# Reordered projections at the start, and a weight load on another DMA queue in the output stage

**Trace summary.** One profiled execution on the slowest core, in us unless ns is written; L12 is line 12 of the kernel. 1 busy time (PEld: TensorE's weight loads), 2 busy tenths in 40 slices (PEclk: granted clock), 3 DMA queues, 4 the chain that ended last, 5 costly groups with the idle time before them and its releaser, 6 DMA issues. The chain is left out here.

```text
span 1905.7 us, 29646 instructions; the slowest of 8 cores (1842.3 to 1905.7 us)
## 1 busy us (share of the span) xinstructions
PE 1548.1 (81%) x9096; PEld 887.0 (47%) x9096; DVE 724.7 (38%) x1527; ACT 541.5 (28%) x901; POOL 101.7 (5%) x117
## 2 busy tenths in 40 slices
PE   0441558999999898999999998999178989898989
PEld 0110223444444343444444443444067878787878
DVE  0232232544543546646646645544012122222212
ACT  3223236446346244344344234335000000000000
POOL 1100010001100100000000000000000000000000
PEclk9966778999999899999999999999589999999999
DMA  9959553426615857257357256000836564756462
GB/s 168 159 123 106 48 80 91 72 87 108 117 65 63 163 95 122 73 94 111 83 95 127 67 73 86 20 7 9 209 105 135 131 135 108 155 126 138 117 148 73
DMA packets 350391, 194.94 MB, mean 102 GB/s; under 512 B 240163, under 2 KB 338468, under 8 KB 343844
## 3 DMA queue, kind: packets, MB, share of 16 engines
q0 software_dynamic: 139040, 92.29, 29.4%
q1 hardware_dynamic: 190756, 80.31, 21.4%
q10 hardware_dynamic: 20448, 20.46, 3.2%
HBM read 177.28 MB, written 32.51 MB: 110 GB/s over the span
## 5 line engine op out<-in xcount | busy, mean ns | idle before, releaser
L624 ACT ACTIVATE et<-pC,bias 128x512 bf16<-128x512 f32 (+3 forms) x240 | 149.9, 625 | 601.9 <-PE pC L611 601.5
L661 PE MATMUL pF<-et,onms 128*128 128x512 bf16 (+3 forms) x640 | 225.3, 354 | 19.4 <-ACT et L624 13.0
L975 PE MATMUL pA<-woc,oTh 128*128 128x256 bf16 x896 | 119.3, 290 | 96.4 <-DVE osl L1005 55.8
L518 PE MATMUL pB<-xnT,wslv 128*128 128x512 bf16 x480 | 116.4, 398 | 90.5 <-DVE prawk L533 90.5
L518 PE MATMUL pA<-xnT,wslk 128*128 128x512 bf16 x480 | 115.8, 396 | 66.1 <-DMA xnT<-xnn 66.0
L635 DVE TENSOR_TENSOR et<-et,trim 128x128 bf16<-128x128 bf16 x256 | 57.0, 225 | 274.6 <-ACT et L624 270.9
L1002 DVE TENSOR_TENSOR osl<-pA,xsl 128x256 f32<-128x256 f32 x64 | 27.2, 425 | 320.4 <-PE pA L982 171.2
L975 PEld LDWEIGHTS pA<-woc,oTh 128*128 128x128 bf16 x896 | 91.2, 103 | 114.8 <-issue 100.3
L663 PE MATMUL pG<-et,vh 128*128 128x512 bf16 (+3 forms) x384 | 138.1, 363 | 0.0
L624 ACT ACTIVATE et<-pD,bias 128x512 bf16<-128x512 f32 (+3 forms) x208 | 130.8, 629 | 3.3 <-PE pD L611 2.7
L611 PE MATMUL pC<-qTh,kTh 128*128 128x512 bf16 (+3 forms) x240 | 84.5, 352 | 56.2 <-ACT et L624 56.2
(11 more groups left out here) (106 smaller groups left out, 1989.1 us busy)
## 6 DMA issues: line engine op xcount, KB each, us to landing
xst<-wf POOLq DMA_DIRECT2D x32, 1024.0 KB, 6.6
xst<-x POOLq DMA_DIRECT2D x16, 1024.0 KB, 16.4
woc<-wo POOLq DMA_DIRECT2D x16, 1024.0 KB, 12.6
wtc<-wtT_scr SPq DMA_DIRECT2D x16, 1024.0 KB, 6.4
xsl<-x SPq DMA_DIRECT2D x128, 128.0 KB, 3.5
y<-osl ACTq DMA_DIRECT2D x128, 128.0 KB, 3.3
wslq<-wq POOLq DMA_DIRECT2D x16, 512.0 KB, 8.7
wslk<-wk POOLq DMA_DIRECT2D x16, 512.0 KB, 10.3
```

The costliest lines, as they stand in the source:

```text
L518: e.matmul(pp[:, 0:CW], wsl[:, it * 128:(it + 1) * 128], bass.AP(xnT, it * S + c * CW, [[NT * S, 128], [1, CW]]), start=(it == 0), stop=False)
L624: e.activation(out=et[slot][:, col0:CW], in_=pc_[:, col0:CW], func=AF.Exp, scale=INV_SQRT_D, bias=bias3[:, :]).then_inc(sems["ac"], 1)
L661: e.matmul(pF[:, col0:CW], onm[:, :], et[slot][:, col0:CW], start=(kt == 0), stop=(kt == nkt - 1))
L975: e.matmul(pp[:, 0:W2], lh, woc[ecb][:, it * W2:(it + 1) * W2], start=(it == 0), stop=False)
```

**Old kernel.**

| what | value |
|---|---|
| two timed runs | 1892.2 us and 2131.41 us |
| profiled execution | 1907.22 us |
| its span on the slowest core | 1905.7 us |
| spans of the 8 cores | 1842.3 to 1905.7 us |
| TensorE busy | 1548.1 us, 81% |
| VectorE busy | 724.7 us, 38% |
| ScalarE busy | 541.5 us, 28% |
| DMA read and written | 177.28 MB and 32.51 MB |

**Computes.**

```python
def reference(x, wq, wk, wv, wo, weight, bias):
    xn = layernorm(x)                                  # x: [8, 2048, 2048]
    q, k, v = xn @ wq, xn @ wk, xn @ wv                # 16 heads of 128
    q, k = rope(q), rope(k)
    attn = softmax(causal(q @ k.T / sqrt(128)))
    out = (attn @ v) @ wo
    scale = mean(abs(weight))
    w_t = clip(round(weight / scale), -1, 1) * scale   # ternary weights
    return x + out + (xn @ w_t.T + bias)
```

**Change tried.** In the first block the first chunk of head 1's projections is planned before the normalization tiles of the next chunk, not after; the same holds for the next two chunks. In the output stage the loads of the first two strips' weights and of the first two tiles of x are planned before the oTh loads; all wtc loads go to the scalar queue instead of the sync queue; and a tile's xnT products come before its oTh products, whose waits follow them.

```diff
@@ heads 0 and 1 @@
             p0(0)
+            p1(0)
             b0(0)
-            p1(0)
             p0(1)
             t = a0(0)
+            p1(1)
             b0(1)
-            p1(1)
             p0(2)
             t()
             t = a0(1)
+            p1(2)
             b0(2)
-            p1(2)
             p0(3)
...
@@ output stage: weights and first x tiles, now ahead of the oTh loads @@
-            wtc_ld = dma("sync", wcp,
+            wtc_ld = dma("scalar", wcp,
...
         if chunks:
             plan_ph2_weights(0)
+            plan_ph2_weights(1)
+        xsl_pre = {}
+        for tb in range(2 if do_ph2 else 0):
+            xsl_pre[tb] = dma("sync", "xs%d" % tb,
...
-            if idx + 1 < len(chunks):
+            if idx + 1 < len(chunks) and idx + 1 not in wld:
                 plan_ph2_weights(idx + 1)
...
@@ output stage: a tile on TensorE @@
+                        e.wait_ge(sems[wcp], wtc_ld)
+                        e.wait_ge(sems["bias"], bias_v)
+                        if dv_gate:
+                            e.wait_ge(sems["dv"], dv_gate)
+                        for it in range(NT):
+                            e.matmul(pp[:, 0:W2],
+                                     bass.AP(xnT, it * S + tt * 128, [[NT * S, 128], [1, 128]]),
+                                     wtc[ecb][:, it * W2:(it + 1) * W2],
+                                     start=(it == 0), stop=False)
                         e.wait_ge(sems[wop], woc_ld)
-                        e.wait_ge(sems[wcp], wtc_ld)
                         if half == 0:
                             for s_, v_ in zip(OTH0, oTh0_ld):
                                 e.wait_ge(sems[s_], v_)
                         else:
                             e.wait_ge(sems["oth1"], oTh1_ld)
-                        e.wait_ge(sems["bias"], bias_v)
-                        if dv_gate:
-                            e.wait_ge(sems["dv"], dv_gate)
...
-                            e.matmul(pp[:, 0:W2], lh,
-                                     woc[ecb][:, it * W2:(it + 1) * W2], start=(it == 0), stop=False)
-                        for it in range(NT - 1):
-                            e.matmul(pp[:, 0:W2],
-                                     bass.AP(xnT, it * S + tt * 128, [[NT * S, 128], [1, 128]]),
-                                     wtc[ecb][:, it * W2:(it + 1) * W2],
-                                     start=False, stop=False)
-                        e.matmul(pp[:, 0:W2],
-                                 bass.AP(xnT, (NT - 1) * S + tt * 128, [[NT * S, 128], [1, 128]]),
-                                 wtc[ecb][:, (NT - 1) * W2:NT * W2],
-                                 start=False, stop=True).then_inc(sems["pe"], 1)
+                            mm = e.matmul(pp[:, 0:W2], lh,
+                                          woc[ecb][:, it * W2:(it + 1) * W2],
+                                          start=False, stop=(it == NT - 1))
+                            if it == NT - 1:
+                                mm.then_inc(sems["pe"], 1)
```

More of the change, by code:

```diff
@@ L885, in build_nc, with plan_ph2_weights @@
         osl_st = [0, 0]
+        chunks = [(half, ec) for half in range(2 if do_ph2 else 0) for ec in range(NEC)]
+        wld = {}
+        def plan_ph2_weights(idx):
+            half, ec = chunks[idx]
+            ecb = idx % 2
+            wop = "wo%d" % ecb
+            wcp = "wc%d" % ecb
+            first = idx < 2
+            woc_ld = dma("gpsimd", wop,
+                         (lambda ec=ec, ecb=ecb: (woc[ecb][:, :],
+                          bass.AP(wo_d.tensor, ec * W2, [[E, 128], [E * 128, NT], [1, W2]]),
+                          False)),
+                         extra_waits=(ph2_finals if first else []) +
+                                     [("pe", woc_used_pe[ecb])])
+            wtc_ld = dma("scalar", wcp,
+                         (lambda ec=ec, ecb=ecb: (wtc[ecb][:, :],
+                          bass.AP(wtT_d.tensor, ec * W2, [[E, 128], [128 * E, NT], [1, W2]]),
+                          False)),
+                         extra_waits=(ph2_finals if first else
+                                      [("sw0", sw_final[0]), ("sw1", sw_final[1])]) +
+                                     [("pe", wtc_used_pe[ecb])])
+            wld[idx] = (woc_ld, wtc_ld)
+        if chunks:
+            plan_ph2_weights(0)
+            plan_ph2_weights(1)
+        xsl_pre = {}
+        for tb in range(2 if do_ph2 else 0):
+            xsl_pre[tb] = dma("sync", "xs%d" % tb,
+                              (lambda tb=tb: (xsl[tb][:, :],
+                               bass.AP(x_d.tensor, tb * 128 * E, [[E, 128], [1, W2]]),
+                               False)),
+                              extra_waits=ph2_finals)
         if do_ph2:
@@ L947, in build_nc @@
                     xsl_first = (half == 0 and ec == 0 and ti < 2)
[L948 to L953, removed]
+                    if xsl_first:
+                        xsl_ld = xsl_pre[tb]
+                    else:
+                        xsl_ld = dma("sync", xsp,
+                                     (lambda tt=tt, tb=tb, ec=ec: (xsl[tb][:, :],
+                                      bass.AP(x_d.tensor, tt * 128 * E + ec * W2, [[E, 128], [1, W2]]),
+                                      False)),
+                                     extra_waits=[("dv", xsl_used_dv[tb])])
                     @on("tensor")
```

**Effect.** Run time went up by 2.6%.

The changed kernel is slower: 1.0258 times the kernel before, 95% interval [1.0198, 1.0318]; whether by more than 2% the interval leaves open. The median of its timed runs is 1957.22 us (12 runs, lowest 1938.31) against 1911.5 us (10 runs, lowest 1887.89). Both medians hold some runs in which one die ran at a lower clock; the ratio leaves these out. The profiled execution took 1956.34 us.

A forecast was written before the change was run, and what follows sets the result against it. TensorE was taken to bound the output stage within a strip, with waits for x between strips. -48 + 5 + 20 = -23 from about 1900 gave 1877 us, range 1848 to 1908.

The forecast's parts named there:

- -48 for the strips of the output stage: Output stage: wtc on the scalar queue lets x come early; 80% of 59.7 us over 14 strips is gained.
- +5 for that stage's start: Output stage's start: the first y store leaves later, as two wtc loads now precede the fourteen oTh loads; +5 us.
- +20 for the first stage: First stage: head 1's projections ahead of normalization make VectorE reach it later; about 20 us lost over three rounds.
- I count on 80%, because the y stores now stand behind wtc: Output-stage strips: of 59.7 us lost waiting for x, 80% comes back, the rest going to y stores queued behind wtc.
- the strips' limit of eight tiles at 3.49 us: Output stage: TensorE limits a strip to eight tiles, 27.92 us, against 32.18 us taken before the change.
- the x wait: Output-stage strips: each waits for a tile of x behind the next strip's wtc load on the sync queue, losing 4.26 us.
- the strongest way to the other side: Whole kernel: y stores behind wtc leave only 20 us gained, first stage costs 25, start 10, giving 1915 us.
- 10.4 us in the first round and half of that in each of the next two: First stage: VectorE starts normalization later by three groups of about 3.45 us, then about half that in two rounds.
- The earlier xn products gained nothing there: Output stage's start: their earlier start is lost, since four tiles fit in front of the first y store anyway.

**Why the prediction was wrong.**

The prediction was 1877 us, from about 1900; the kernel became 1.0258 [1.0198, 1.0318] times as long, with a median of 1957.22 us. Its three terms were -48 for the strips of the output stage, +5 for that stage's start and +20 for the first stage. Measured, as means over the eight cores, they were +16.6, +8.5 and +27.0, together 52.1 us.

The output stage works in strips. Each strip loads two weights of 1 MB, woc and wtc, and stores eight tiles y, which VectorE puts into two buffers (osl) in turn. The change moved the wtc loads from the sync queue to the scalar queue, which also takes the y stores.

**The main cause.** The first stage's new order costs 27.0 us, and the output stage, which was to pay for it, lost 16.6 us, most of it because the y stores of each strip now wait behind the 1 MB load of wtc on the scalar queue. With wtc alone put back on the sync queue, the part from the first y store on fell from 520.3 to 507.5 us (503.7 before the change), and the way to that store from 67.7 to 60.7 us (59.2); with the old order of the first stage alone, the first block fell from 1336.0 to 1304.2 us and the ratio to before was 1.0078 [1.0023, 1.0132].

**The step that failed: "I count on 80%, because the y stores now stand behind wtc".** The queueing was seen, and priced at 20% of the gain. It took all of it and more. By the trace that price would have held for a wtc that lands as fast as on the sync queue, in 6.4 us: a y store goes out about 5 us into the strip, and the buffer that it frees is wanted about 6 us after that. But wtc took 14.4 us on the scalar queue, so the first y store of a strip landed 11 to 13 us after its issue; with two osl buffers VectorE, and then TensorE, stood still at the third and fifth tile. In the strips after the stage's start TensorE waited 56.9 us for VectorE's additions on the slowest core, where it had waited 42.6 us before the change. VectorE's own waits turned from x (112.5 us, and 36.7 for y) to y (171.5 us). By themselves they are no measure of the loss: with woc held back until wtc had landed VectorE still waited 180.7 us for y, while TensorE waited only 7.8 us for VectorE in the strips.

**Why wtc was slow.** It had lost its place, not its queue. Before, the sync queue sent wtc 0.43 us ahead of woc; the scalar queue has to issue the old strip's last y store first, which waits for VectorE, and sent wtc 1.41 us behind woc. Up to 1459 us, 4.9 us after its issue, wtc had the DMA engines almost to itself before the change; after it the two loads moved the same number of packets, 939 each, from 1456 to 1462 us. With wtc on the scalar queue and woc held back until the strip's first tile was done, wtc landed in 8.5 us and the part from the first y store on took 451.7 us: 52.0 less than before, where the prediction had -48. With wtc on the sync queue but 0.80 us behind woc, it landed in 13.0 us and that part took 606.7 us. The forecast gave wtc no landing time on its new queue. In the trace of before the two issue times are less than half a microsecond apart, and the runs show that the landing time hangs on which of them is first.

The Trainium skill, in "DMA: Bandwidth & Descriptors", section "Issuing engines are not separate DMA queues", says that transfers started by the scalar, sync or gpsimd engine run on the same 16 DMA engines and interleave, so that another issuing engine saves issue time only. The traces agree: the landing time of wtc went with its place before or behind woc, 6.4 to 8.5 against 13.0 to 14.4 us, on either queue.

**The buffer depth turns lateness into time.** With four osl buffers in place of two, and wtc as late as in the changed kernel (14.1 us), a strip took 27.95 us and the kernel 0.9836 [0.9686, 0.9987] of the time before. So the strips' limit of eight tiles at 3.49 us was read rightly, and taking the x wait away was worth what was forecast; it came back as a wait for y. The prediction named y stores behind wtc as the strongest way to the other side, at 1915 us. Its prices there for the first stage and the start, 25 and 10 us, were close to the 27.0 and 8.5 measured, but it let the strips keep 20 us of the gain, and they lost 16.6.

**The first stage: the order right, the clock left out.** The new order puts three projection groups of head 1 ahead of the normalization. The forecast was 10.4 us in the first round and half of that in each of the next two, 20 in all, since VectorE reaches the normalization later. On core 0 its first row of the first round came 10.5 us later (timeline of VectorE, before and then after):

```profile
80.13 1.35 DVE L285 TENSOR_SCALAR xnn<-xst,mv,rstd 128x2048 bf16<-128x2048 f32 x1 [0.79 <-ACT rstd L278]
```

```profile
90.61 1.35 DVE L285 TENSOR_SCALAR xnn<-xst,mv,rstd 128x2048 bf16<-128x2048 f32 x1 [0.79 <-ACT rstd L278]
```

The projections of head 0 that wait for the normalized rows (xnT) began 11.7, 18.8 and 26.0 us later in the three rounds (timeline of TensorE, core 0, the first group of each, before and then after):

```profile
112.02 3.40 PE L518 MATMUL pA<-xnT,wslk 128*128 128x512 bf16 x15 [3.62 <-DMA xnT<-xnn]
...
165.46 3.40 PE L518 MATMUL pA<-xnT,wslk 128*128 128x512 bf16 x15 [2.24 <-DMA xnT<-xnn]
...
217.19 3.40 PE L518 MATMUL pA<-xnT,wslk 128*128 128x512 bf16 x15
```

```profile
123.73 5.51 PE L518 MATMUL pA<-xnT,wslk 128*128 128x512 bf16 x15 [35.64 <-DMA xnT<-xnn]
...
184.23 5.97 PE L518 MATMUL pA<-xnT,wslk 128*128 128x512 bf16 x15 [34.55 <-DMA xnT<-xnn]
...
243.17 5.52 PE L518 MATMUL pA<-xnT,wslk 128*128 128x512 bf16 x15 [30.09 <-DMA xnT<-xnn]
```

What the forecast left out is the clock. Before, TensorE had just done a projection group of head 1 when xnT arrived; now it has stood idle for over 30 us. The view by windows of core 0 after (busy us of each engine, then the granted clock, the DMA share and GB/s) has the clock at its lower level, 1.2 of 2.4 GHz, in the idle stretch and most of the first group:

```profile
110.00:123.70 13.70, 0.00 (x0) 0.00 (x0) 1.87 (x4) 3.06 (x6) 0.53 (x1) 0.50 0.79 215
123.70:129.00 5.30, 5.27 (x15) 1.99 (x16) 0.00 (x0) 0.00 (x0) 0.00 (x0) 0.59 0.00 0
```

In three rounds these groups took 5.51, 5.97 and 5.52 us for 3.40, together 6.8 us more. With the delay that earlier slow groups had left taken off, the order itself cost 11.7, 4.9 and 4.6 us: 21.3, against the 20 of the forecast. With the 6.8 us that makes 28.1, and the first block of core 0 became 28.05 us longer. Before, the slow group was one of head 1's, at 103.43 us, which ran while the transposes were still under way and cost nothing. On other cores some of head 0's groups were slow before, too: over the eight cores they cost 6.4 us after against 1.3 before, so the clock makes about 5 of the 27.0 us. This is read from the traces; no run took the clock's part away by itself.

**The start of the output stage: right in kind, short in size.** The forecast was that the first y store leaves later, behind wtc and fourteen ordered oTh loads, by 5 us; it was 8.5 (67.7 us into the stage against 59.2), and 60.7 with wtc on the sync queue again. The earlier xn products gained nothing there, as forecast: that run keeps them, and before the change the way took 59.2 us.

**What to carry to other kernels.**

Before a transfer is moved to another queue, look up what it will stand behind there, what will stand behind it, and which large transfer goes out first afterwards; then see whether the buffers of the transfers behind it cover the longer wait. A long wait of TensorE may cost nothing, because another engine's chain takes that time anyway. Work put into such a wait gains only what the next wait on the path does not take back, and where it also needs the engine that feeds the path, it lengthens the path.

**What the runs showed of the hardware.**

Two loads of 1 MB that were issued within 1.7 us of each other did not start together, and which was issued first decided when the other's packets began (times from the packet records of the slowest core). Before the change wtc was issued 0.4 to 0.7 us ahead: its first packet moved 1.0 to 1.1 us after its issue, woc's first 4.0 to 5.4 us after its own, when wtc was nearly through, and wtc landed in 6.4 us. After the change woc was ahead by 1.1 to 1.7 us: its first packet moved 2.2 to 2.9 us after its issue, wtc's first 4.0 to 5.0 us after its own. From then on the two shared evenly, 939 packets each in six microseconds, and wtc landed in 14.4 us, at about the same moment as woc. On the sync queue and 0.80 us behind, it landed in 13.0 us.

The Trainium skill, in "DMA: Bandwidth & Descriptors", section "Queues, rings and completion order", says that each DMA engine goes round its queues in turn, packet by packet. The equal counts agree with it. Why the load that is issued second starts so late, no run shows.
